# Moving the quantisation of the up and down weights from the end of the attention into the gate projection

## The chip, the cores and the metric

One core of one Trainium2 chip runs the whole program. The metric is the device time of the program in microseconds (us); the kernel before has a median of 633.62 us over three runs. Engines: PE multiplies matrices, DVE (VectorE) and ACT (ScalarE) work on tiles, POOL (GpSimd) does powers and starts the gathers, SP issues the other DMAs. Each engine takes its instructions strictly in the order of its program; engines wait for one another through semaphores.

## The reference, cut to what matters

A one-layer language-model tower over 2 x 2048 tokens of width 256:

```
h = base[x] + 2 * lora_A[x] @ lora_B
h = h + attn(layernorm(h))          # causal linear attention, 8 heads of 32, RMS norm, Wo
x = act_qdq(layernorm(h))           # one scale for the whole tensor: max|x| / 32767
up   = act_qdq(x @ lpbq(w_up).T);  gate = act_qdq(x @ lpbq(w_gate).T)
gate = act_qdq(gate * qdq_u16(sigmoid(gate)))
h = h + act_qdq(gate * up) @ lpbq(w_down).T
# lpbq: per block of 32 weights s = max|w| / 7, then round(w / s) * s
```

The three weights are 768 x 256 (gate, up) and 256 x 768 (down). `act_qdq` needs the largest value of a whole tensor, so the gate projection can't start before the last token has passed the attention.

## The kernel before, in words

**Stages.** The 4096 tokens make 32 tiles of 128 (TILES). The attention is a software pipeline over iterations i = -2 to 36, one tile entering in each; i below 8 and from 28 on are written out, the ones between are a counted loop (`run_pipeline`). In iteration i PE projects tile i to k, v and q (L1229 to L1249), forms scores of tile i-1 (L1267), turns tile i-3's normalised output o_n (L1316), does the outputs and the state of tile i-2 (L1340 to L1355), turns xn2 of tile i-4 (L1375), and multiplies tile i-3 with Wo (L1397). DVE makes o_n (L947) at the start of an iteration, from ACT's squares (L623) and DVE's sums (L1008 to L1013) of the iteration before and a power on POOL (L557, and L563 for the second norm). After the last tile the largest |x| gives the scale, and the gate projection runs over 8 groups of 512 tokens: in each, PE does 6 x 6 products of 128 x 512 (L1418 to L1423), ACT copies the banks out and quantises the next group's x, and DVE takes the low half of x (L1044) and the group's maxima (L1052). Then come two passes of the up projection, and the down projection.

**Weights of the feed-forward.** Each is quantised in place on DVE: block maxima; `rounded` = a multiplication by the reciprocal steps (L890) and a rounding (L895); then a second multiplication by the scaled steps (`times_step`, L890 again). PE turns two 128 x 128 pairs at a time into a PSUM bank (`turn_weights`, L1207), nine parts in all, three to a matrix; ACT copies the high half in f16 (`w_part`, L573) and DVE subtracts for the low half (`low_weights`, L937). Today `rounded` of up and gate runs at the end of iteration 1. The last multiplications come at iterations 31 (up), 32 (gate) and 34 (down), and down's rounding at 33, each between the masked scores and the sums of squares on DVE. The turns follow Wo's product in iterations 32, 33, 34, ACT's copies and DVE's low parts come first thing in the next one; down's low parts follow the scale of x. PE starts the gate projection only after all nine low parts.

**Order of work.** It is written out by hand: the place of a step in an engine's program is its place in time. A step at the end of DVE's iteration i stands ahead of everything of iteration i+1:

```
                if i in weight_steps:
                    weight_steps[i]()
```

Of the kernel before, what the change touches and what calls it, by code (L numbers as in the profile page):

```python
# [21 lines left out]
ALU = mybir.AluOpType  # L22
# [23 lines left out]
def lm_tower(nc, x, base, lora_a, lora_b, wq, wk, wv, wo, norm_w, w_gate, w_up, w_down, out):  # L46
# [27 lines left out]
    with ExitStack() as ctx:  # L74
        def sb(name, shape, dt=F32):
            return ctx.enter_context(nc.sbuf_tensor(name, shape, dt))
# [25 lines left out]
        scales = sb("scales", [P, 32])  # L102
        idx = sb("idx", [P, TILES], I32)
# [43 lines left out]
        xn2 = in_big([2, D])  # L147

# [17 lines left out]
        ffn_nat = in_x(3 * KD * FF)  # L166
        quant32 = quant[:].bitcast(F32)
        xn2_t = quant32[:, 0:KD * TILES * P].rearrange("p (k n) -> p k n", k=KD)
        attn_nat = quant32[:, KD * TILES * P:KD * TILES * P + 4 * KD * D].rearrange(
            "p (w k n) -> p w k n", w=4, k=KD)  # L170
        x16 = quant[:, 2 * KD * TILES * P:2 * KD * TILES * P + 2 * KD * GW].rearrange(
            "p (s k n) -> p s k n", s=2, k=KD)
        NBLK = 3 * KD * FF // QBLOCK
        blk = big[:, big_at[0]:big_at[0] + 3 * NBLK].rearrange("p (a b) -> p a b", a=3)
        idx_rows = big[0:TILES, big_at[0] + 3 * NBLK:big_at[0] + 3 * NBLK + P]
        idx_raw = big[0:TILES, big_at[0] + 3 * NBLK + P:big_at[0] + 3 * NBLK + 2 * P].bitcast(I32)

# [208 lines left out]
        def w_part(n, low):  # L386

            which, k = n // 3, 2 * (n % 3)
            if which == 2:
                return (down_hi, down_lo)[low][:, k:k + 2, :]  # L390
            return ((up_hi, up_lo), (gate_hi, gate_lo))[which][low][:, :, k * P:(k + 2) * P]
# [31 lines left out]
        def _(sp):  # L423
# [8 lines left out]
            for n, w in enumerate((w_up, w_gate, w_down)):  # L432
                width = KD * FF
                sp.dma_start(ffn_nat[:, n * width:(n + 1) * width].rearrange("p (k n) -> p k n", n=w.shape[1]),
                             w.rearrange("(k p) n -> p k n", p=P)).then_inc(ffn_w_loaded, 16)
# [135 lines left out]
        def _(act):  # L571
# [99 lines left out]
            gate_group(0, 1)  # L671
            gate_group(1, 0)
            with act.Fori(1, GROUPS // 2 - 1) as q:
                for s in range(2):
                    gate_group(q * 2 + s, 1 - s)
            gate_group(GROUPS - 2, 1)
# [85 lines left out]
        def _(dve):  # L762
# [87 lines left out]
            blocks = ffn_nat.rearrange("p (b q) -> p b q", q=QBLOCK)  # L850
            step, rstep, fstep = blk[:, 0], blk[:, 1], blk[:, 2]
# [5 lines left out]
            def block_maxima(w):  # L857
                return dve.tensor_reduce(of(w, step), of(w, blocks), AX.X, ALU.max, apply_absolute_value=True)
# [29 lines left out]
            def times_step(w, s):  # L888

                return dve.tensor_tensor(of(w, blocks), of(w, blocks),  # L890
                                         of(w, s).unsqueeze(2).to_broadcast([P, NBLK // 3, QBLOCK]), ALU.mult)

            def rounded(w):
                link(times_step(w, rstep))
                link(dve.tensor_scalar(ffn_nat[:, w * KD * FF:(w + 1) * KD * FF],  # L895
                                       ffn_nat[:, w * KD * FF:(w + 1) * KD * FF], ROUNDER, -ROUNDER,
                                       ALU.add, ALU.add))

            weight_steps = {-1: first_maxima, 0: last_maxima, 1: pick_matrix_maxima, 2: matrix_scales}
# [33 lines left out]
            def low_weights(i):  # L933

                for n in weights_due(i):
                    dve.wait_ge(ffn_w_hi, n + 1)
                    dve.tensor_tensor(w_part(n, 1), w_bank(n), w_part(n, 0), ALU.subtract).then_inc(ffn_w_lo, 1)  # L937

            def iteration(g, u):
                i = GT * g + u if fixed(g) else None  # L940
                if i != TILES + 3:
                    low_weights(None if i is None else i - 1)
# [96 lines left out]
            low_weights(TILES + 2)  # L1039
# [21 lines left out]
            low_x(1, 1)  # L1061
            group_max(0)
            low_x(2, 0)
            group_max(1)
            with dve.Fori(1, GROUPS // 2 - 1) as q:
                for s in range(2):
                    low_x(q * 2 + (s + 1), 1 - s)
                    group_max(q * 2 + s)
            low_x(GROUPS - 1, 1)
            group_max(GROUPS - 2)  # L1070
# [3 lines left out]
            scale_of(absmax[:, 0:HALVES + 1], gate_max, HALVES + 1, (S_X, FROM_F16[:, 1:2]), S_GATE, C_GATE)  # L1074
# [20 lines left out]
            def silu_half(q, s):  # L1095
                c = s
                last = fixed(q) and SLOTS * q + c == HALVES - 1
                if half_due(q, c):
                    up_half(q, c)
                    if last:  # L1100
                        largest_per_row(up_absmax[:], up_seen, GROUPS * MF, (S_X, FROM_F16[:, 0:1]))
# [59 lines left out]
        def _(pe):  # L1161
# [33 lines left out]
            def turn_weights(n):  # L1195

                which, k0 = n // 3, 2 * (n % 3)
                nat = ffn_nat[:, which * KD * FF:(which + 1) * KD * FF]
# [16 lines left out]
            def iteration(g, u):  # L1215
# [184 lines left out]
                for n in weights_due(i):  # L1400

                    pe.wait_ge(ffn_w_quantised, n // 3 + 1)
                    pe.wait_ge(probs_ready, 2 * TILES)
                    if n >= HG:
                        pe.wait_ge(ffn_w_lo, n - HG + 1)
                    turn_weights(n)
# [20 lines left out]
            pe.wait_ge(ffn_w_lo, 9)  # L1427
# [9 lines left out]
            run_groups(pe, gate_group, GROUPS)  # L1437
# [83 lines left out]
```

## Time and profile before

| | |
|---|---|
| median of three runs | 633.62 us (631.16 to 636.12) |
| the profiled execution | 634.61 us, span 632.3 us |
| mean granted clock of PE | 0.943 of full |
| busy: PE / DVE / ACT / POOL | 553.0 / 453.8 / 329.8 / 215.6 us |
| attention | to about 327 us of the span |
| first product of the gate projection | 332.06 us |
| end of the gate projection's products | about 398 us |

Times in the rows are us from the start of the span. A row of an engine's order of time gives start and length, engine, line, operation, output and inputs, and in brackets how long the engine was idle before it and what ended that. The granted clock is a share of TensorE's full speed: 1.00 is 2.4 GHz and 0.50 is 1.2 GHz. Matmuls are pipelined, so their lengths overlap.

### The profile page before, as it was taken

What the parts mean: (1) busy time and instruction counts of PE and PEld (TensorE: products, weight loads), DVE (VectorE), ACT (ScalarE), POOL (GpSimd) and SP (SyncE); (2) the same over time, 40 slices, a digit from 0 to 9 for tenths busy, and PEclk for the clock granted to TensorE, in tenths of its full rate; (3) what the DMA queues carried; (4) which work ended last, traced back from release to release, by engine and by line L of the source; (5) the groups of instructions that cost most, each with busy time, mean ns of one, the idle gap of its engine ahead of it and who ended that gap; (6) DMA issues with size and microseconds to landing.
All of it is one profiled execution on the core that took longest, in us unless ns stands there. A gap on an engine that the chain in (4) does not pass through costs nothing.

```text
span 632.3 us, 11429 instructions
## 1 busy us (share of the span) xinstructions
PE 553.0 (87%) x3914; PEld 367.8 (58%) x3914; DVE 453.8 (72%) x850; ACT 329.8 (52%) x481; POOL 215.6 (34%) x270
## 2 busy tenths in 40 slices
PE   3479999999999999998839999978886999749997
PEld 2247777777777777776724444433332444338886
DVE  2675888888787878888872555499999698845442
ACT  0322444444344444443334666799990777758770
POOL 7134777777777777755510000000000000000000
PEclk9966999999999999999769999979999999959999
DMA  7000111111111111100000000000000000022443
GB/s 239 13 18 10 35 34 29 34 35 31 28 34 34 34 34 34 34 18 19 9 18 0 0 0 0 2 0 1 0 0 0 0 1 0 0 67 72 134 135 126
DMA packets 18954, 20.69 MB, mean 33 GB/s; under 512 B 2760, under 2 KB 17648, under 8 KB 18928
## 3 DMA queue, kind: packets, MB, share of 16 engines
q1 hardware_dynamic: 16368, 16.02, 7.8%
q0 software_dynamic: 2560, 4.33, 2.8%
q8 instruction: 15, 0.25, 0.2%
q14 instruction: 11, 0.09, 0.1%
HBM read 11.95 MB, written 8.39 MB: 32 GB/s over the span
## 4 chain that ended last, share of the span: by engine, by line
PE 67%; issue 12%; DVE 9%; ACT 7%; POOL 3%; DVEq 1%; ACTq 0%; POOLq 0%
PE side_ps L1355 9%; PE scores_ps L1418 4%; PE side_ps L1423 3%; PE side_ps L1419 3%; PE side_ps L1418 3%; PE scores_ps L1419 3%; PE scores_ps L1423 3%; PE side_ps L1340 3%; PE scores_ps L1267 3%; PE side_ps L1397 3%; ACT big L573 3%; PE side_ps L1286 2%; ACT big L706 2%; PE side_ps L1348 2%; DVE big L1103 2%
## 5 line engine op out<-in xcount | busy, mean ns | idle before, releaser
L573 ACT ACTIVATE big<-side_ps 128x256 f16<-128x256 f32 (+5 forms) x169 | 66.4, 410 | 90.3 <-PE side_ps L1348 28.8
L573 ACT ACTIVATE quant<-big,scales 128x1536 int16<-128x1536 f32 (+2 forms) x48 | 74.9, 1562 | 14.9 <-DVE scales L797 14.9
L573 ACT ACTIVATE big<-side_ps,scales 128x256 f32<-128x256 f32 x96 | 38.9, 472 | 48.7 <-PE side_ps L1233 47.7
L1355 PEld LDWEIGHTS side_ps<-big 128*128 128x128 f32 x512 | 63.1, 201 | 0.0
L1355 PE MATMUL side_ps<-big 128*128 128x33 f32 x512 | 63.0, 279 | 0.0
L557 POOL TENSOR_TENSOR onorm<-meansq,minus_half 128x8 f32<-128x8 f32 x32 | 52.8, 1651 | 24.1 <-DVE meansq L1013 24.1
L1085 DVE TENSOR_REDUCE absmax<-big 128x1 f32<-128x1536 f32 (+1 forms) x32 | 55.8, 1746 | 0.0
L921 DVE TENSOR_SCALAR big<-big,meanvar,rstd 128x256 f32 (+1 forms) x64 | 39.1, 610 | 14.2 <-POOL rstd L563 8.1
L1418 PE MATMUL side_ps<-xregion,up_hi 128*128 (+1 forms) x96 | 38.3, 399 | 8.0 <-DVE up_absmax L1092 8.0
L1267 PE MATMUL scores_ps<-big 32*128 32x128 f32 x512 | 44.7, 322 | 0.0
L984 DVE TENSOR_TENSOR big<-scores_ps,xregion 128x512 f32<-128x512 f32 x64 | 43.3, 680 | 0.0
L1418 PE MATMUL scores_ps<-xregion,up_hi 128*128 (+1 forms) x96 | 36.4, 380 | 6.0 <-DVE up_absmax L1092 6.0
L1419 PE MATMUL side_ps<-xregion,up_lo 128*128 (+1 forms) x96 | 38.3, 399 | 0.0
L573 ACT ACTIVATE xregion<-quant 128x1536 f16<-128x1536 int16 (+2 forms) x24 | 32.2, 1341 | 10.6 <-PE side_ps L1490 5.6
L1419 PE MATMUL scores_ps<-xregion,up_lo 128*128 (+1 forms) x96 | 36.4, 379 | 0.0
L623 ACT ACTIVATE big<-side_ps 128x264 f32<-128x264 f32 x32 | 12.5, 392 | 45.1 <-PE side_ps L1355 45.1
L517 POOL DMA_INDIRECT big<-in_L_tok_base_weight,idx_slot x32 | 34.0, 1061 | 5.8 <-issue 4.7
L1267 PEld LDWEIGHTS scores_ps<-big 32*128 32x128 f32 x512 | 32.2, 189 | 4.9 <-issue 0.7
L1138 DVE TENSOR_TENSOR xregion<-quant,xregion 128x1536 f16<-128x1536 int16 x16 | 15.3, 959 | 26.1 <-ACT xregion L573 26.1
L517 POOL DMA_INDIRECT big<-in_L_tok_lora_A,idx_slot x32 | 30.2, 943 | 9.7 <-issue 9.7
L927 DVE SCALAR_TENSOR_TENSOR big<-side_ps,big 128x256 f16<-128x256 f32 x64 | 27.0, 422 | 8.3 <-ACT big L573 5.4
L1103 DVE SCALAR_TENSOR_TENSOR big<-big,quant 128x1536 f32<-128x1536 int32 (+1 forms) x16 | 28.0, 1752 | 6.4 <-ACT big L573 6.4
(168 smaller groups left out, 1400.0 us busy)
## 6 DMA issues: line engine op xcount, KB each, us to landing
h_kept<-big SPq DMA_DIRECT2D x32, 128.0 KB
xregion<-h_kept SPq DMA_DIRECT2D x8, 512.0 KB, 3.9
out_h<-xregion SPq DMA_DIRECT2D x16, 256.0 KB, 2.3
xregion<-in_L_ffn_w_up SPq DMA_DIRECT2D x1, 768.0 KB
xregion<-in_L_ffn_w_gate SPq DMA_DIRECT2D x1, 768.0 KB
xregion<-in_L_ffn_w_down SPq DMA_DIRECT2D x1, 768.0 KB
big<-in_L_tok_base_weight,idx_slot POOLq DMA_INDIRECT x32, 2.9
big<-in_L_tok_lora_A,idx_slot POOLq DMA_INDIRECT x32, 2.4
```

The source lines that it names most:

```text
L517: pool.indirect_dma_start(dst[:, n], None, table, bass.IndirectOffsetOnAxis(ap=idx_slot[:, n:n + 1], axis=0)).then_inc(gathered[n], 16)
L557: pool.tensor_tensor(onorm[:, c % 2], meansq[:, c % 2], minus_half[:], ALU.pow).then_inc(onorm_ready, 1)
L573: return act.activation(dst, src, ACT.Copy, scale=scale)
L921: dve.tensor_scalar(dst[:, c % 2:c % 2 + 1], h_all[:, at(g * GT + c, 1), :], meanvar[:, c % 2, which, 0:1], rstd[:, c % 2, which:which + 1 ...
L984: dve.tensor_tensor(probs[:, (u - 1) % 2, r].rearrange("p r n t -> p r (n t)"), scores_ps[:, r, 0:NG * P], causal.rearrange("p (r n) -> p ...
L1085: dve.tensor_reduce(absmax[:, at(q * SLOTS + c, 1)], half_of(big, q, c), AX.X, ALU.max, apply_absolute_value=True).then_inc(done, 1)
L1103: dve.scalar_tensor_tensor(out=half_of(big, q, c), in0=half_of(big_steps, q, c), scalar=QMAX_SIG, in1=half_of(quant, q, c), op0=ALU.min, o ...
L1267: last = pe.matmul(scores_ps[:, r, n * P:(n + 1) * P], qkt_ring[rows, (u - 1) % GT, NG + n], qkt_ring[rows, (u - 1) % GT, n], start=True, ...
L1355: last = pe.matmul(lo_bank[:, h * DV:(h + 1) * DV], probs[:, c % 2, h % HG, h // HG], v_ring[:, c % GT, h], start=False, stop=(h == H - 1) ...
L1418: pe.matmul(bank, hi[:, k, cols], xh[:, k, xs], start=(k == 0), stop=False)
L1419: pe.matmul(bank, lo[:, k, cols], xh[:, k, xs], start=False, stop=False)
L1423: last = pe.matmul(bank, hi[:, k, cols], xl[:, k, xs], start=False, stop=(k == KD - 1))
```

## The change

The matrices are numbered gate, up, down instead of up, gate, down. At iteration 1 nothing is rounded any more. Gate is rounded and scaled at the end of iteration 3 (`quantised(0)`, three linked operations on 128 x 1536), and turned at iteration 32. Up is rounded and scaled on DVE after the low half of x of group 1 of the gate projection, down after that of group 2. Their six parts are turned on PE in pairs after groups 2, 3 and 4, in two banks that the projection leaves free, and copied by ACT and DVE at the end of their group. PE now starts the gate projection after three low parts, and the up projection after all nine. Up's and down's natural weights lie in the region `quant`, the attention's natural weights in `big`, the scaled block steps in a tile of their own. DVE's, ACT's and part of PE's loops over groups are written out.

```
+        up_nat = quant32[:, nat_at:nat_at + KD * FF]
+        down_nat = quant32[:, nat_at + KD * FF:nat_at + 2 * KD * FF]
+        ffn_nat = (gate_nat, up_nat, down_nat)
...
         def w_bank(n):
-            return banks[n % HG].rearrange("p (k n) -> p k n", k=2)
+            bank = banks[n] if n < 3 else (banks[HG - 1], turn_bank)[n % 2]
+            return bank.rearrange("p (k n) -> p k n", k=2)
         def weights_due(i):
-            w = -1 if i is None else i - TILES
-            return range(3 * w, 3 * w + 3) if 0 <= w < 3 else range(0)
+            return range(3) if i == TILES else range(0)
+        FIRST_LATE = 2
+        def weights_after(n):
+            late = n - FIRST_LATE if fixed(n) else -1
+            return range(3 + 2 * late, 5 + 2 * late) if 0 <= late < 3 else range(0)
...
 ACT, gate_group(n):
                 keep(n, 0)
                 quantise_x(n + 1, s)
                 keep(n, 1)
+                for k in weights_after(n):
+                    act.wait_ge(ffn_w_turned, k + 1)
+                    copy(w_part(k, 0), w_bank(k)).then_inc(ffn_w_hi, 1)
...
 DVE:
             def pick_matrix_maxima():
                 pick_largest(3, spare_scores)
-                rounded(0)
-                rounded(1)
...
+            def quantised(w):
+                rounded(w)
+                times_step(w, fstep).then_inc(ffn_w_quantised, 1)
-            weight_steps = {-1: first_maxima, 0: last_maxima, 1: pick_matrix_maxima, 2: matrix_scales}
+            weight_steps = {-1: first_maxima, 0: last_maxima, 1: pick_matrix_maxima, 2: matrix_scales,
+                            3: lambda: quantised(0)}
...
-                if i == TILES + 1:
-                    rounded(2)
-                elif i in (TILES - 1, TILES, TILES + 2):
-                    times_step(min(i - (TILES - 1), 2), fstep).then_inc(ffn_w_quantised, 1)
...
-            low_weights(TILES + 2)
...
+            for n in range(GROUPS - 1):
+                low_x(n + 1, (n + 1) % 2)
+                if n < 2:
+                    quantised(n + 1)
+                group_max(n)
+                low_weights(weights_after(n))
...
 PE:
-            pe.wait_ge(ffn_w_lo, 9)
+            pe.wait_ge(ffn_w_lo, 3)
...
-            run_groups(pe, gate_group, GROUPS)
+            def late_weights(n):
+                for k in weights_after(n):
+                    pe.wait_ge(ffn_w_quantised, k // 3 + 1)
+                    if k >= 5:
+                        pe.wait_ge(ffn_w_lo, k - 1)
+                    turn_weights(k)
+            for n in range(FIRST_LATE + 3):
+                gate_group(n)
+                late_weights(n)
+            with pe.Fori(FIRST_LATE + 3, GROUPS) as k:
+                gate_group(k)
+            pe.wait_ge(ffn_w_lo, 9)
```

## Rows read from the trace of the kernel before

**Rows 1.** Busy time by stretch: stretch, length, engines' busy time (instructions), PE clock, DMA, GB/s

```profile
80.00:100.00 20.00, 19.92 (x191) 15.54 (x190) 16.62 (x49) 8.99 (x26) 15.62 (x20) 1.00 0.12 34
...
360.00:380.00 20.00, 19.67 (x92) 8.55 (x90) 9.76 (x8) 11.90 (x10) 0.00 (x0) 1.00 0.00 0
```

**Rows 2.** Chain that ended last, iteration 4: start, us, engine, tile, line

```profile
68.03 0.31 PE side_ps L1316 x2
...
72.91 0.66 PE side_ps L1397 x6
```

**Rows 3.** DVE's order of time, iteration 1 and the end of iteration 3

```profile
43.48 1.74 DVE L890 TENSOR_TENSOR xregion<-xregion,big 128x1536 f32<-128x1536 f32 x1
45.26 0.96 DVE L895 TENSOR_SCALAR xregion<-xregion 128x1536 f32<-128x1536 f32 x1
...
49.48 0.42 DVE L958 TENSOR_TENSOR big<-big,side_ps 128x256 f32<-128x256 f32 x1 [0.47 <-PE side_ps L1286]
...
67.23 0.15 DVE L915 TENSOR_SCALAR vareps<-meanvar 128x1 f32<-128x1 f32 x1
67.43 0.42 DVE L947 TENSOR_TENSOR big<-side_ps,onorm 128x256 f32<-128x256 f32 x1
```

**Rows 4.** POOL's order of time, iterations 30, 31 and 33

```profile
286.30 0.76 POOL L553 TENSOR_TENSOR big<-big 128x264 f32<-128x264 f32 x1
...
293.52 2.14 POOL L553 TENSOR_TENSOR big<-big 128x264 f32<-128x264 f32 x1
...
315.94 1.65 POOL L557 TENSOR_TENSOR onorm<-meansq,minus_half 128x8 f32<-128x8 f32 x1 [0.64 <-DVE meansq L1013]
```

**Rows 5.** DVE's order of time, iterations 31, 33 and 34

```profile
292.81 2.25 DVE L890 TENSOR_TENSOR xregion<-xregion,big 128x1536 f32<-128x1536 f32 x1
294.98 0.71 DVE L1008 TENSOR_SCALAR denom<-big 128x8 f32<-128x8 f32 x1
...
314.74 0.60 DVE L1008 TENSOR_SCALAR denom<-big 128x8 f32<-128x8 f32 x1
...
318.97 0.42 DVE L947 TENSOR_TENSOR big<-side_ps,onorm 128x256 f32<-128x256 f32 x1
```

**Rows 6.** ACT's order of time, the squares of iterations 31 and 33

```profile
293.94 0.39 ACT L623 ACTIVATE big<-side_ps 128x264 f32<-128x264 f32 x1 [1.31 <-PE side_ps L1355]
...
313.05 0.39 ACT L623 ACTIVATE big<-side_ps 128x264 f32<-128x264 f32 x1 [1.31 <-PE side_ps L1355]
```

**Rows 7.** PE's order of time, iterations 32 to 34

```profile
298.46 0.69 PE L1316 MATMUL side_ps<-ident,big 128*128 128x128 f32 x2 [3.00 <-DVE big L947]
...
300.70 3.46 PE L1355 MATMUL side_ps<-big 128*128 128x33 f32 x16
...
304.44 1.49 PE L1397 MATMUL side_ps<-xregion,big 128*128 128x256 f16 x6
...
309.97 0.44 PE L1316 MATMUL side_ps<-ident,big 128*128 128x128 f32 x2 [1.79 <-DVE big L947]
...
311.15 1.87 PE L1355 MATMUL side_ps<-big 128*128 128x33 f32 x16
...
313.10 0.82 PE L1397 MATMUL side_ps<-xregion,big 128*128 128x256 f16 x6
313.76 1.47 PE L1207 MATMUL scores_ps<-ident,xregion 128*128 128x128 f32 x12
319.44 0.69 PE L1316 MATMUL side_ps<-ident,big 128*128 128x128 f32 x2 [4.21 <-DVE big L947]
```

**Rows 8.** Busy time by stretch, iterations 32 and 33

```profile
298.50:305.50 7.00, 7.00 (x33) 6.63 (x34) 5.24 (x9) 1.55 (x4) 2.98 (x3) 0.50 0.01 2
310.00:315.20 5.20, 5.20 (x46) 4.92 (x46) 4.51 (x6) 2.28 (x6) 3.31 (x2) 1.00 0.00 0
```

**Rows 9.** DVE's order of time, the gate projection's groups 1 and 6

```profile
349.39 0.69 DVE L1044 TENSOR_TENSOR xregion<-quant,xregion 128x1024 f16<-128x1024 int16 x1 [4.03 <-ACT xregion L573]
...
389.83 0.69 DVE L1044 TENSOR_TENSOR xregion<-quant,xregion 128x1024 f16<-128x1024 int16 x1 [3.89 <-ACT xregion L573]
```

More of the change, by code:

```diff
@@ L147, in lm_tower @@
         xn2 = in_big([2, D])
+        attn_nat = in_big([4, KD, D])
         xreg32 = xregion[:].bitcast(F32)
@@ L390, in w_part @@
                 return (down_hi, down_lo)[low][:, k:k + 2, :]
-            return ((up_hi, up_lo), (gate_hi, gate_lo))[which][low][:, :, k * P:(k + 2) * P]
+            return ((gate_hi, gate_lo), (up_hi, up_lo))[which][low][:, :, k * P:(k + 2) * P]
         def w_bank(n):
-            return banks[n % HG].rearrange("p (k n) -> p k n", k=2)
+            bank = banks[n] if n < 3 else (banks[HG - 1], turn_bank)[n % 2]
+            return bank.rearrange("p (k n) -> p k n", k=2)
         def weights_due(i):
-            w = -1 if i is None else i - TILES
-            return range(3 * w, 3 * w + 3) if 0 <= w < 3 else range(0)
+            return range(3) if i == TILES else range(0)
[3 more added lines that the diff above has]
+            return range(3 + 2 * late, 5 + 2 * late) if 0 <= late < 3 else range(0)
         def attn_w_part(n, low):
@@ L431, in _ @@
                              norm_w.rearrange("(d o) -> d o", o=1)).then_inc(attn_w_loaded, 16)
-            for n, w in enumerate((w_up, w_gate, w_down)):
-                width = KD * FF
-                sp.dma_start(ffn_nat[:, n * width:(n + 1) * width].rearrange("p (k n) -> p k n", n=w.shape[1]),
+            for nat, w in zip(ffn_nat, (w_gate, w_up, w_down)):
+                sp.dma_start(nat.rearrange("p (k n) -> p k n", n=w.shape[1]),
                              w.rearrange("(k p) n -> p k n", p=P)).then_inc(ffn_w_loaded, 16)
@@ L670, in _ @@
                 act.wait_ge(h2_stored[n], 16 * (TILES // GT))
[L671 to L676, printed above, removed]
+            for n in range(GROUPS - 1):
+                gate_group(n, (n + 1) % 2)
             keep(GROUPS - 1, 0)
@@ L846, in _, with blocks @@
                                          ).then_inc(attn_w_lo, 1)
-            blocks = ffn_nat.rearrange("p (b q) -> p b q", q=QBLOCK)
-            step, rstep, fstep = blk[:, 0], blk[:, 1], blk[:, 2]
+            step, rstep, fstep = blk[:, 0], blk[:, 1], block_scales[:]
+            def blocks(w):
+                return ffn_nat[w].rearrange("p (b q) -> p b q", q=QBLOCK)
             def of(w, values):
@@ L857, in block_maxima @@
             def block_maxima(w):
-                return dve.tensor_reduce(of(w, step), of(w, blocks), AX.X, ALU.max, apply_absolute_value=True)
+                return dve.tensor_reduce(of(w, step), blocks(w), AX.X, ALU.max, apply_absolute_value=True)
             def first_maxima():
@@ L894, in rounded @@
                 link(times_step(w, rstep))
[L895 to L899 removed]
+                link(dve.tensor_scalar(ffn_nat[w], ffn_nat[w], ROUNDER, -ROUNDER, ALU.add, ALU.add))
+            def quantised(w):
[3 more added lines that the diff above has]
+                            3: lambda: quantised(0)}
             dve.wait_ge(consts_ready, 1)
@@ L931, in _, with low_weights @@
             o_bank = lo_bank[:, 0:H * DV].rearrange("p (h d) -> p h d", h=H)
-            def low_weights(i):
-                for n in weights_due(i):
+            def low_weights(parts):
+                for n in parts:
                     dve.wait_ge(ffn_w_hi, n + 1)
@@ L940, in iteration @@
                 i = GT * g + u if fixed(g) else None
-                if i != TILES + 3:
-                    low_weights(None if i is None else i - 1)
+                low_weights(weights_due(None if i is None else i - 1))
                 c = u - 3
@@ L1060, in _ @@
             low_x(0, 0)
[L1061 to L1070, printed above, removed]
+            for n in range(GROUPS - 1):
+                low_x(n + 1, (n + 1) % 2)
[3 more added lines that the diff above has]
+                low_weights(weights_after(n))
             set_max(GROUPS - 1, 0)
@@ L1197, in turn_weights @@
                 which, k0 = n // 3, 2 * (n % 3)
-                nat = ffn_nat[:, which * KD * FF:(which + 1) * KD * FF]
+                nat = ffn_nat[which]
                 for a in range(2):
```

22 lines of the change are left out of this document (10 added, 12 removed).

## The prediction

> **What bounds the kernel now.** I read the stretches of the span first, then the chain of waits, then each engine's order of time around the three places that the diff touches. Two stretches of 20 us give the frame [rows 1]: in the steady attention PE is busy 19.92 of 20 us and DVE 16.62, in the gate projection PE 19.67 for 92 products. PE bounds both; its instructions run in program order, and so does every other engine. So a change costs where it makes PE wait, and gains where PE waits today. There are three such places.
>
> The head of the attention. At iteration 4 the chain goes straight on to PE's two turns of o_n (L1316) at 68.03, and the product with Wo (L1397) begins at 72.91 [rows 2]. DVE makes that o_n (L947) at 67.43, right behind the last step of iteration 3 (L915 at 67.23) and with no idle time of its own [rows 3]. Nothing lies between.
>
> The end of the attention. Here PE does wait: 3.00 us, 1.79 us and 4.21 us ahead of the turns of iterations 32, 33 and 34, each time for DVE's o_n [rows 7], and its granted clock is 0.50 behind the first of these waits and 1.00 behind the second, which are the levels of 1.2 and 2.4 GHz [rows 8].
>
> The gate projection. DVE sits idle for 4.03 us, later 3.89 us, in each group; the six groups from the second on (first and last row shown) are 40.44 / 5 = 8.09 us apart [rows 9], and 36 products at 19.67 / 92 = 0.214 us [rows 1] make 7.70, so PE has 0.39 us of slack in a group, spent in waiting for ACT's x.
>
> **Part 1: the head, a new stall.** Today iteration 1 rounds two matrices: one multiplication is 1.74, one rounding 0.96 [rows 3]. They end at 49.01 and the next instruction (L958 at 49.48) still waits for PE, so taking them out there gains nothing; PE is the cover, and it stays. In exchange iteration 3 gets the whole of gate's work (multiply, round, multiply) behind L915, that is ahead of iteration 4's L947: 1.74 + 1 + 1.76 is 4.5 us if it runs alone, with 0.05 between linked steps. But POOL has its power for the second norm in that place. How the two engines meet is seen at iteration 31: POOL's L553 takes 2.14 beside the multiplication of 2.25 and 0.76 without one [rows 4, 5]; it ends 0.60 after that multiplication does. So I add one short POOL operation that slips in between two DVE steps, some 0.55: 5.1 us. The Trainium skill ("SBUF — State Buffer", "Who interferes with whom") says that DVE and GpSimd share one pair of ports as an exclusive lock, held for a whole instruction; by it the price is 5.1, without it 4.5, and the two rows of L553 agree with it.
>
> Behind the quantisation on DVE wait: o_n, therefore L1316 on PE, and with in-order issue all of PE. Its work ahead of L1316 in iteration 4 is as early as before, so the wait is the whole 5.1 us. PE is busy all the time afterwards, so nothing gives it back. Ends: 4.5 and 6.0 (a second POOL operation between). Moving POOL's two gathers of that iteration back by as much costs nothing: their tile is turned two iterations later, some 16 us.
>
> Part 1b, the clock. No row shows a wait in the steady attention. The nearest are those at the end: 3.00 us was followed by 0.50, 1.79 by 1.00 [rows 7, 8]. 5.1 lies beyond the first, so I take the fall. Its price: from L1316 to the end of L1397 took 304.44 + 1.49 - 298.46 = 7.47 us at 0.50 and 313.10 + 0.82 - 309.97 = 3.95 at 1.00, a ratio of 1.89. The same stretch in the head is 72.91 + 0.66 - 68.03 = 5.54 [rows 2], so 0.89 x 5.54 = **4.9 us**. Ends: 0 (no fall), and 9.8 if a second such stretch runs at half rate.
>
> **Part 2: the end of the attention, the gain.** Only gate's turns stay, at iteration 32, with its three copies and low parts at 33. Gone are the multiplications of 31, 32 and 34, rounding and multiplication at 33, and the turns, copies and low parts of two matrices. What of this is on the path:
> - Iteration 31: squares are ready at 293.94 + 0.39 = 294.33 [rows 6], but DVE is in L890 until 295.06 and then waits for POOL; L1008 ends at 295.69 [rows 5] and would end at 294.5. **1.15 us**.
> - Iteration 32: the wait of 3.00 shrinks to 1.85, nearest to the 1.79 that kept full clock. So 7.47 becomes 3.95: **3.5 us** (other end 0).
> - Iteration 33: squares ready at 313.44 [rows 6], L1008 ends at 315.34, would at 313.65: 1.7. The power ends at 315.94 + 1.65 = 317.59 [rows 4] and o_n starts at 318.97, because gate's low parts stand ahead of it: 1.35 more. Together **3.0 us**. In the new kernel gate's low parts stand ahead of o_n an iteration earlier, in the place of up's, which is as today.
> - Against it: at iteration 33 PE, now fast through the turns (12 in 1.47 [rows 7]), waits longer for the same low parts. I follow them: products done, ACT's copies, three low parts and o_n, and come to a wait of some 2.9 us, nearest to the 3.00 that lost the clock. Up to the last product of L1355, which is what the squares wait for, that costs (300.70 + 3.46 - 298.46) - (311.15 + 1.87 - 309.97) = 5.70 - 3.05 = **2.65 us** [rows 7]. Other end 0.
> Sum: 1.15 + 3.5 + 3.0 - 2.65 = **5.0 us gained**. Ends 4.15 (clock lost at 32, kept at 33) and 7.65 (kept at both). The turns of down and its parts behind iteration 34 lie beside ACT's first quantisation of x, and taking them away gains nothing.
>
> **Part 3: the gate projection, the bill.** Twenty-four turns (8 after each of groups 2, 3, 4) at 1.47 / 12 = 0.12 [rows 7] are 0.98 us a time on PE, less the slack of 0.39: 3 x 0.59 = 1.8 us. On DVE up's and down's 4.5 us each meet an idle time of 4.03: DVE comes to the low part of x for group 2 0.5 us late, and PE has its first four products (0.86) as a cushion of which it already uses most (the low part of x ends at 349.39 + 0.69, just behind the group's start); I take 0.5 us once. For group 3 the second 4.5 leave it about level, since group 3 starts later by the turns. ACT's six copies lie beside the next group's products, and so do the low parts, of which two stand ahead of the next maxima. Sum **2.3 us** lost, ends 1.5 and 4 (PE waiting at both groups and behind each change between turns and products). Written-out loops in place of the counted ones change neither engine's work; I put zero, ends -0.5 and +0.5.
>
> DMA: the same three loads in another order, all waited for together; the place of the four attention matrices moves; nothing on a path.
>
> **Sum.** +5.1 + 4.9 - 5.0 + 2.3 = **+7.3 us** on the profiled execution's 634.61, 641.9. That execution lies 1.0 above the median of 633.62, so the forecast is 640.9.
>
> **Rivals.**
> - **A, the stall without the clock.** PE keeps full rate through the new wait: +5.1 - 5.0 + 2.3 = +2.4, 636.0; with full clock at both tail iterations (7.65) -0.25, 633.4. For it: the granted clock changes at points that the program doesn't set. Against: 5.1 is well beyond the 3.00 that lost it. 0.15.
> - **B, the other side: the quantisation at iteration 3 is covered.** If PE had 5 us of other work ahead of L1316 there, or DVE stood that far ahead, the head would cost 0: -5.0 + 2.3 = -2.7, 630.9, and 628.3 with the best end of part 2. It decides from the point at which o_n is ready 5 us before PE asks for it. Against: L947 runs with no idle ahead of it and PE asks 0.2 us after its end. 0.10.
> - **C, the clock stays down for a second stretch**, as in the first iterations: +4.9 more, 645.8. 0.08.
>
> **Numbers.** Forecast 0.67, A 0.15, B 0.10, C 0.08. Within the forecast the end of the attention can give 2.65 more (638.2) or 0.85 less, the head and the gate 2 us either way. What a measurement tells from no change is about 1%, 6.3 us; the forecast's 7.3 lies just beyond it, so it holds cases of two kinds: about two thirds slower, one third within. Slower 0.67 x 0.66 + 0.08 = 0.52; faster only in B with everything else at its best, 0.05; the rest, 0.43, within 1%. Range 633 to 647: A's better end and C's middle are in, B and the tail of C are out. The forecast's own range is 637 to 644.
>
> **What would show it.** Right: DVE's three steps of gate between L915 and L947 at iteration 3, PE idle some 5 us ahead of the turns of iteration 4, granted clock 0.50 behind it; the first product of the gate projection only some 5 us later than today, not 5 us earlier; group distances of 8.7 us three times. Wrong: no idle time of PE around 68 us, a tail that shortens by over 8 us, or a gate projection longer by over 4.

## The result and the profile after

The changed kernel takes 637.61 us (median of 20 runs) against 631.67 us for the kernel before (20 runs): ratio 1.0084, 95% interval 1.0055 to 1.0112, some 5.3 us slower. Forecast was +7.3. A ratio leaves out runs over 1.5% above their kernel's fastest, which here are three of e2's thirteen (its profiled one of 640.6 us among them) and two of e4's twelve. The two profiled executions seem to say less: span 633.0 us against 632.3. To see why, each trace is cut at PE's own marks: the first product of the projections of iterations 0, 4 and 8 (L1229), the product with Wo of iteration 31 (L1397), the first gate product (L1418), and ACT's first quantisation of gate. The marks of the changed kernel stand in PE's and ACT's order of time (start and length in us, engine, line, operation, output and inputs, count, idle time before it and what ended it; the lines are shifted, L1233 is L1229 of before, L1401 is L1397, L1420 is L1418):

```profile
24.72 0.58 PE L1233 MATMUL side_ps<-xregion,big 128*128 128x512 f16 x1 [0.56 <-ACT big L584]
...
60.06 0.39 PE L1233 MATMUL side_ps<-xregion,big 128*128 128x512 f16 x1
...
102.36 0.38 PE L1233 MATMUL side_ps<-xregion,big 128*128 128x512 f16 x1
...
298.58 0.82 PE L1401 MATMUL side_ps<-xregion,big 128*128 128x256 f16 x6
...
330.70 0.58 PE L1420 MATMUL scores_ps<-xregion,gate_hi 128*128 128x512 f16 x1 [3.18 <-ACT xregion L584]
...
404.51 1.58 ACT L584 ACTIVATE quant<-big,scales 128x1536 int16<-128x1536 f32 x1 [3.27 <-DVE scales L807]
```

The same marks of the kernel before:

```profile
24.63 0.58 PE L1229 MATMUL side_ps<-xregion,big 128*128 128x512 f16 x1 [0.56 <-ACT big L573]
...
65.26 0.39 PE L1229 MATMUL side_ps<-xregion,big 128*128 128x512 f16 x1
...
97.68 0.38 PE L1229 MATMUL side_ps<-xregion,big 128*128 128x512 f16 x1
...
293.99 0.82 PE L1397 MATMUL side_ps<-xregion,big 128*128 128x256 f16 x6
...
332.06 0.58 PE L1418 MATMUL scores_ps<-xregion,gate_hi 128*128 128x512 f16 x1 [3.18 <-ACT xregion L573]
...
403.46 1.58 ACT L573 ACTIVATE quant<-big,scales 128x1536 int16<-128x1536 f32 x1 [3.27 <-DVE scales L797]
```

The stretches between the marks, in us, for all traces of this study (differences of such rows; "rest" runs from the last mark to the end of the span; e5, e6, e10 and e11 ran once, for their trace):

| trace | iterations 0-3 | 4-7 | 8-31 | end of attention | gate projection | rest |
|---|---|---|---|---|---|---|
| before | 40.62 | 32.43 | 196.31 | 38.07 | 71.40 | 228.83 |
| before, again (e10) | 36.79 | 32.43 | 196.32 | 36.73 | 71.69 | 229.03 |
| changed | 35.34 | 42.30 | 196.22 | 32.12 | 73.81 | 228.45 |
| changed, again (e11) | 33.34 | 42.31 | 196.23 | 32.15 | 73.79 | 228.45 |
| e1_split | 33.98 | 40.72 | 196.35 | 35.74 | 74.47 | 228.78 |
| e2_fill | 42.05 | 36.73 | 196.22 | 35.46 | 73.12 | 230.51 |
| e3_early | 42.19 | 32.28 | 196.22 | 32.22 | 73.56 | 228.32 |
| e4_head_only | 36.09 | 41.31 | 196.82 | 38.17 | 71.86 | 226.65 |
| e5_turns_twice | 33.80 | 42.31 | 196.20 | 32.11 | 76.44 | 228.87 |
| e6_spread | 33.84 | 42.33 | 196.21 | 32.09 | 73.61 | 228.61 |
| e8_spread_end2 | 38.24 | 32.85 | 196.18 | 33.29 | 73.91 | 228.73 |
| e7_ends_filled | 41.34 | 33.10 | 196.17 | 29.77 | 71.32 | 228.52 |
| e9_best | 38.03 | 32.28 | 196.22 | 29.29 | 70.74 | 230.24 |

Between the first two traces the change adds 9.87 in iterations 4 to 7, takes 5.95 off the end of the attention, adds 2.41 to the gate projection and takes 0.47 elsewhere: +5.86, close to the measured difference. What hides it in the spans is the first column. In iterations 0 to 3 PE has the same instructions in the changed kernel, its repeat, e1, e2, e5 and e6, and they take from 33.34 to 42.05 us; the kernel before takes 40.62 and 36.79. The busy time by stretch (stretch, length, busy time of PE, its weight loads, DVE, ACT, POOL, then PE's granted clock, DMA share, GB/s), of the changed kernel and then of e2, has the reason, a granted clock of 0.86 against 0.68:

```profile
24.72:60.06 35.34, 29.25 (x207) 18.88 (x208) 22.49 (x54) 10.68 (x29) 13.38 (x18) 0.86 0.05 13
```

```profile
24.65:66.70 42.05, 36.09 (x207) 24.05 (x208) 22.07 (x54) 10.97 (x29) 13.42 (x18) 0.68 0.04 11
```

So most of that column is the chance of the clock, and it favoured the changed kernel's trace by 5.3 us. Not all of it need be chance: the seven traces whose iteration 1 still rounds a matrix (before, e10, e3, e4, e7, e8, e9) take 36.09 to 42.19, and five of the six without take less than any of them, 33.34 to 35.34. What may lie behind that stands below under "Nothing gained at iteration 1".

**The head.** DVE's order of time at the end of iteration 3, then POOL's and PE's of the same stretch, all of the changed kernel; they answer [rows 3], [rows 4] and [rows 2]:

```profile
62.03 0.15 DVE L929 TENSOR_SCALAR vareps<-meanvar 128x1 f32<-128x1 f32 x1
62.11 1.75 DVE L901 TENSOR_TENSOR xregion<-xregion,big 128x1536 f32<-128x1536 f32 x1
63.89 0.96 DVE L906 TENSOR_SCALAR xregion<-xregion 128x1536 f32<-128x1536 f32 x1
64.89 1.76 DVE L901 TENSOR_TENSOR xregion<-xregion,block_scales 128x1536 f32<-128x1536 f32 x1
66.56 0.41 DVE L960 TENSOR_TENSOR big<-side_ps,onorm 128x256 f32<-128x256 f32 x1
```

```profile
62.27 2.62 POOL L574 TENSOR_TENSOR rstd<-vareps,minus_half 128x1 f32<-128x1 f32 x1
```

```profile
67.04 0.69 PE L1320 MATMUL side_ps<-ident,big 128*128 128x128 f32 x2 [4.20 <-DVE big L960]
...
71.47 3.46 PE L1359 MATMUL side_ps<-big 128*128 128x33 f32 x16
```

The three steps run with no idle time between L929 and o_n (L960), and PE waits 4.20 us for it. Behind the wait the sixteen products of L1359 take 3.46 us, the length they had at half rate [rows 7]. The busy time by stretch says the same (columns as above):

```profile
60.00:62.80 2.80, 2.80 (x29) 1.64 (x27) 2.52 (x8) 1.21 (x4) 2.19 (x2) 1.00 0.14 47
67.00:79.00 12.00, 11.96 (x53) 9.48 (x54) 6.00 (x18) 2.35 (x7) 4.63 (x7) 0.50 0.04 13
```

1.00 ahead of the wait, 0.50 for twelve us behind it.

**The end of the attention.** PE's order of time in the changed kernel, against [rows 7]:

```profile
302.04 0.44 PE L1320 MATMUL side_ps<-ident,big 128*128 128x128 f32 x2 [1.98 <-DVE big L960]
...
303.21 1.87 PE L1359 MATMUL side_ps<-big 128*128 128x33 f32 x16
...
305.17 0.82 PE L1401 MATMUL side_ps<-xregion,big 128*128 128x256 f16 x6
...
309.81 0.44 PE L1320 MATMUL side_ps<-ident,big 128*128 128x128 f32 x2 [2.52 <-DVE big L960]
...
310.99 3.06 PE L1359 MATMUL side_ps<-big 128*128 128x33 f32 x16
...
317.72 0.69 PE L1320 MATMUL side_ps<-ident,big 128*128 128x128 f32 x2 [1.91 <-DVE big L960]
```

The wait of iteration 32 fell from 3.00 to 1.98 and full rate held (1.87); that of iteration 33 grew from 1.79 to 2.52, and the clock fell inside the sixteen products (3.06 in place of 1.87).

**The gate projection.** DVE's low parts of x for groups 2 and 3 (L1052), PE's wait for the first of them, and PE's turns (L1211) behind group 2:

```profile
349.18 0.68 DVE L1052 TENSOR_TENSOR xregion<-quant,xregion 128x1024 f16<-128x1024 int16 x1
...
357.55 0.68 DVE L1052 TENSOR_TENSOR xregion<-quant,xregion 128x1024 f16<-128x1024 int16 x1
```

```profile
349.92 0.60 PE L1425 MATMUL scores_ps<-xregion,gate_hi 128*128 128x512 f16 x2 [0.20 <-DVE xregion L1052]
...
356.83 0.60 PE L1211 MATMUL side_ps<-ident,quant 128*128 128x128 f32 x4
357.27 0.60 PE L1211 MATMUL scores_ps<-ident,quant 128*128 128x128 f32 x4
357.71 0.38 PE L1420 MATMUL scores_ps<-xregion,gate_hi 128*128 128x512 f16 x1
```

DVE has lost the idle time that it had there [rows 9], and PE waits 0.20 us for it once. The distances between the first products of successive groups, 0 to 8 (from the rows of that line), are 10.12, 7.87, 9.03, 8.64, 8.64, 8.04, 8.05 and 7.78 us, against 9.49, 8.05, 8.09, 8.13, 8.08, 8.09, 8.05 and 7.78 before.

### The profile page after: what moved, and what is told of

It is laid out like the page before. It is cut to its first block, busy times and chain, and to the rows that moved or that the text cites. A ratio compares the mean times of both kernels' runs of the same rounds, so it can differ in the third digit from the quotient of the medians.

```text
span 633.0 us, 11337 instructions
## 1 busy us (share of the span) xinstructions
PE 549.6 (87%) x3914; PEld 364.6 (58%) x3914; DVE 451.3 (71%) x850; ACT 328.9 (52%) x481; POOL 211.7 (33%) x270
## 3 DMA queue, kind: packets, MB, share of 16 engines
q0 software_dynamic: 2560, 4.33, 2.7%
## 4 chain that ended last, share of the span: by engine, by line
PE 65%; issue 12%; DVE 11%; ACT 7%; POOL 3%; DVEq 1%; ACTq 0%; POOLq 0%
PE side_ps L1359 9%; PE side_ps L1344 3%; PE scores_ps L1420 3%; PE scores_ps L1425 3%; PE scores_ps L1421 3%; PE side_ps L1420 3%; PE side_ps L1421 3%; PE side_ps L1425 3%; PE side_ps L1401 3%; PE scores_ps L1271 3%; ACT big L584 3%; PE side_ps L1290 2%; PE side_ps L1352 2%; ACT big L716 2%; DVE big L1107 2%
## 5 line engine op out<-in xcount | busy, mean ns | idle before, releaser
L1359 PE MATMUL side_ps<-big 128*128 128x33 f32 x512 | 62.6, 278 | 0.0
L1359 PEld LDWEIGHTS side_ps<-big 128*128 128x128 f32 x512 | 62.6, 199 | 0.0
L1420 PE MATMUL side_ps<-xregion,up_hi 128*128 (+1 forms) x96 | 38.3, 399 | 8.4 <-DVE up_absmax L1096 8.4
L1420 PE MATMUL scores_ps<-xregion,up_hi 128*128 (+1 forms) x96 | 36.4, 380 | 6.0 <-DVE up_absmax L1096 6.0
L584 ACT ACTIVATE xregion<-quant 128x1536 f16<-128x1536 int16 (+1 forms) x24 | 32.2, 1341 | 10.1 <-PE side_ps L1504 5.2
L971 DVE TENSOR_TENSOR big<-big,side_ps 128x256 f32 (+1 forms) x32 | 13.5, 421 | 28.3 <-PE side_ps L1290 28.3
L553 POOL TENSOR_TENSOR rstd<-vareps,minus_half 128x1 f32<-128x1 f32 x32 | 18.1, 565 | 44.2 <-DVE vareps L929 44.0
```

The source lines that it names most:

```text
L584: return act.activation(dst, src, ACT.Copy, scale=scale)
L1359: last = pe.matmul(lo_bank[:, h * DV:(h + 1) * DV], probs[:, c % 2, h % HG, h // HG], v_ring[:, c % GT, h], start=False, stop=(h == H - 1) ...
L1420: pe.matmul(bank, hi[:, k, cols], xh[:, k, xs], start=(k == 0), stop=False)
```

## The experiments

**e1_split.** The three steps of gate behind three iterations.

```
-                            3: lambda: quantised(0)}
+                            3: lambda: link(times_step(0, rstep)),
+                            4: lambda: link(dve.tensor_scalar(ffn_nat[0], ffn_nat[0], ROUNDER, -ROUNDER, ...)),
+                            5: lambda: times_step(0, fstep).then_inc(ffn_w_quantised, 1)}
```

> The three steps of gate's quantisation stand at the ends of iterations 3, 4 and 5, one each, instead of all three behind iteration 3. Theory (a wait of PE, and behind it a clock that falls): DVE's work ahead of o_n is the same in sum, so PE still waits some 4.2 us, but in three waits of at most 1.75, and the granted clock stays at 1.00; some 5 us less than the changed kernel, +1 us on the kernel before (ratio 0.999 to 1.004). Rival (the wait alone is the price, the clock costs nothing since PE catches up): as the changed kernel, +5 to +6 us (ratio 1.008).

Measured 1.0116 (1.0048 to 1.0184), and 40.72 us in iterations 4 to 7. The expectation was wrong in one point. The waits are short, as expected (PE's order of time):

```profile
62.91 0.44 PE L1323 MATMUL side_ps<-ident,big 128*128 128x128 f32 x2 [1.53 <-DVE big L963]
85.44 0.44 PE L1323 MATMUL side_ps<-ident,big 128*128 128x128 f32 x2 [1.42 <-DVE big L963]
```

but the first of them lost the clock all the same (busy time by stretch):

```profile
60.00:62.80 2.80, 1.38 (x22) 0.97 (x20) 2.63 (x5) 1.20 (x3) 2.73 (x2) 1.00 0.15 50
65.00:73.00 8.00, 8.00 (x37) 6.96 (x37) 3.92 (x12) 1.58 (x5) 4.17 (x6) 0.50 0.04 11
```

The middle step, at the end of iteration 4, was then hidden behind the slow PE, so of the 40.72 - 32.43 = 8.29 us over the kernel before 1.53 + 1.42 = 2.95 us are waits, and 5.3 us remain for the clock. A short wait is no protection. The rival (no price of the clock) gave a total inside the interval, but by another way: the clock's price is there, the split did not remove it. e2 decides.

**e2_fill.** The wait stays, PE is kept busy in it.

```
+                if i == 4:
+                    for _ in range(36):
+                        pe.matmul(spare_scores, wq_t[:, 0, 0, 0:P], wkv_t[:, 0, 0, 0:D], start=True, stop=True, ...)
```

> The changed kernel, and on PE 36 products of 256 columns into an unused half bank ahead of the turns of o_n in iteration 4; their result is not used. They take 36 x 0.11 = 3.9 us at full clock, inside the wait of 4.2. Theory (wait plus clock): o_n comes as late as before, the granted clock stays at 1.00 behind it, 5 us less than the changed kernel, +1 us on the kernel before (0.999 to 1.004). Rival (wait alone): +5 to +7 us. If the wait is shorter than 3.9 us in some executions, the products add up to 1 us there.

Measured 0.9981 (0.9941 to 1.0021). PE's order of time, then the busy time by stretch:

```profile
69.31 4.09 PE L1316 MATMUL scores_ps<-xregion 128*128 128x256 f16 x36
73.67 0.44 PE L1324 MATMUL side_ps<-ident,big 128*128 128x128 f32 x2 [0.27 <-DVE big L960]
```

```profile
69.00:73.00 4.00, 4.00 (x43) 3.49 (x40) 3.93 (x3) 0.41 (x2) 3.69 (x3) 1.00 0.04 12
73.70:80.00 6.30, 6.26 (x52) 5.09 (x53) 4.89 (x14) 2.35 (x7) 3.19 (x6) 1.00 0.04 5
```

DVE is as late as before, PE asks for o_n at the same place in its order, and the granted clock stays at 1.00. Iterations 4 to 7 take 36.73 us: 4.30 over the kernel before, the wait alone. The rest of the 9.87, 5.57 us, was the clock. Shown, not argued. The trace is of a run of 640.6 us; it is long in iterations 0 to 3 (42.05) and in the rest (230.51), not in this stretch.

**e4_head_only.** The kernel before with the move of gate alone.

```
                 rounded(0)
-                rounded(1)
+            def gate_now():
+                rounded(1)
+                link(times_step(1, fstep))
+            weight_steps = {..., 2: matrix_scales, 3: gate_now}
-                elif i in (TILES - 1, TILES, TILES + 2): ...
+                elif i == TILES - 1:
+                    times_step(0, fstep).then_inc(ffn_w_quantised, 2)
+                elif i == TILES + 2:
+                    times_step(2, fstep).then_inc(ffn_w_quantised, 1)
```

> The kernel before, with gate alone rounded and scaled behind iteration 3 (not rounded at iteration 1, not scaled at iteration 32); up, down, the end of the attention and the gate projection as before. Theory (wait plus clock): +9 us on the kernel before (+7.5 to +11, ratio 1.012 to 1.017); the end of the attention hardly changes, as iteration 32's multiplication ended before the squares were ready. Rival (wait alone): +4 us (1.006). Rival (head costs nothing, the loss of the changed kernel lies in the gate projection): 0.

Measured 1.0077 (1.0029 to 1.0124), +4.9 us, below the expectation, whose lower end (1.012) the interval just reaches; the trace has +8.88 in iterations 4 to 7, as expected, 4.32 of it the wait, and an end of the attention as before (38.17). So the place of the loss is shown by the trace, its mean size less sharply. Why the runs show less than the trace stays open; the rounding that this kernel takes out of iteration 1 may give something back there.

**e3_early.** The head undone: gate rounded at iteration 1 again, scales and last multiplication in iteration 2 ahead of the sums of squares.

```
                 pick_largest(3, spare_scores)
+                rounded(0)
...
-            weight_steps = {..., 1: pick_matrix_maxima, 2: matrix_scales, 3: lambda: quantised(0)}
+            weight_steps = {..., 1: pick_matrix_maxima}
...
+                if i == 2:
+                    matrix_scales()
+                    times_step(0, fstep).then_inc(ffn_w_quantised, 1)
                 c = u - 2
```

> Undoes the head alone: gate is rounded at the end of iteration 1 again, and the scales and gate's last multiplication stand in iteration 2 ahead of the sums of squares, where DVE waits for PE. The rest is the changed kernel. Theory: no wait of PE at iteration 4, the head costs 0 to 1.5 us, and what remains is the end of the attention (-5) and the gate projection (+2.3): -3 us on the kernel before (-4.5 to -1.2, ratio 0.993 to 0.998). Rival (the end of the attention gains less than it seems, its gain in the one trace being chance): +1 to +3 us (1.002 to 1.005).

Measured 1.0005 (0.9963 to 1.0047). Iterations 4 to 7 are back at 32.28, the end of the attention stays short at 32.22, the gate projection long at 73.56. The loss of the head is gone; of the gain that should be left only a part can be in the ratio, whose interval reaches the expected range at its edge. Whether the steps in iteration 2 cost PE something when the clock is already up there is open: in this trace PE ran much of iterations 0 to 3 at half rate (42.19 us), which hides them.

**e5_turns_twice.** `for a in range(2)` in the turns becomes `for a in (range(2) if n < 3 else (0, 1, 0, 1))`.

> The changed kernel with every turn of up and down made twice on PE into the same place (48 in place of 24, the results the same). Read from the length of the gate projection alone (first product to the first instruction of the next stage; 71.40 us before, 73.81 in the changed kernel's trace). Theory (the bill is PE's turns on a chain that PE bounds): 24 x 0.11 = 2.6 us more, 76.4 us. Rival (the bill is DVE's lateness for the low part of x): unchanged, 73 to 74.5 us.

Measured 76.44 us, as expected: the distances of groups 2 to 4 become 9.90, 9.52 and 9.52, each 0.87 or 0.88 more, which is 8 x 0.11 (the eight extra turns behind a group). PE's turns are on the path, one for one.

**e6_spread.** One part behind each of groups 1 to 6.

```
-            late = n - FIRST_LATE if fixed(n) else -1
-            return range(3 + 2 * late, 5 + 2 * late) if 0 <= late < 3 else range(0)
+            return range(n + 2, n + 3) if fixed(n) and 1 <= n < GROUPS - 1 else range(0)
...
-            for n in range(FIRST_LATE + 3):
+            for n in range(GROUPS):
...
-            with pe.Fori(FIRST_LATE + 3, GROUPS) as k:
-                gate_group(k)
```

> The changed kernel with the six late parts turned one at a time behind groups 1 to 6, instead of in pairs behind 2, 3 and 4; PE's, ACT's and DVE's loops follow. Read from the length of the gate projection. Theory (each group has 0.3 to 0.4 us of slack on PE, a pair uses it three times, single parts six times): 6 x (0.44 - 0.35) = 0.5 us over the kernel before instead of 1.8, plus the wait for DVE once: 72 to 72.8 us. Rival (each change between turns and products costs by itself): 74 us or more.

Measured 73.61 us: nearer to the rival's number, but not for its reason. The distances from group 1 on are 8.22, 8.24, 8.97, 8.21, 8.21, 8.21 and 7.77: five of the six single parts cost 0.12 to 0.17 us, little more than the 0.09 that the expectation had. The third has PE waiting for DVE, which now takes up's low part ahead of the next low part of x (PE's order of time):

```profile
357.32 0.61 PE L1424 MATMUL scores_ps<-xregion,gate_hi 128*128 128x512 f16 x2 [0.59 <-DVE xregion L1051]
```

and group 0 still starts at half rate (10.15). Both causes are tried next.

**e8_spread_end2 and e7_ends_filled.** e8 is e6 with gate rounded at iteration 1 and its last multiplication at the end of iteration 2. e7 adds to e8 products whose result is not used:

```
+            def keep_warm(n, w):
+                for _ in range(n):
+                    pe.matmul(scores_ps[:, HG - 1, NG * P:], w[:, 0:P], w[:, 0:2 * P], start=True, stop=True, ...)
+                keep_warm({TILES: 12, TILES + 1: 16, TILES + 2: 16}.get(i, 0), wkv_t[:, 0, 0])
                 c = u - 3                      # the turns of o_n
+                keep_warm(16 if i == TILES + 3 else 0, wkv_t[:, 0, 0])
                 c = u - 4                      # the turns of xn2
...
+            pe.wait_ge(ffn_w_lo, 3)
+            keep_warm(8, gate_hi[:, 0])
             spread_largest()
-            pe.wait_ge(ffn_w_lo, 3)
+            keep_warm(24, gate_hi[:, 0])
```

> As e6_spread, and the head mended in another way than e3_early: gate is rounded at the end of iteration 1 as in the kernel before, the scales stay at the end of iteration 2 and gate's last multiplication (1.75 us) follows them there. Theory: PE asks for iteration 3's o_n about 1 us after DVE could have it, so the head costs 0.8 us; iterations 4 to 7 take 32.4 us as in the kernel before; the end of the attention gains 2.5 to 6, the gate projection costs 1: -3 us on the kernel before (ratio 0.991 to 0.999). Rival (a short wait in the head loses the clock as well, as 1.53 us did in e1_split): iterations 4 to 7 take 36 us or more, ratio 1.000 to 1.005.

> As e8_spread_end2, and PE gets products of 256 columns whose result is not used (into half a bank that nobody reads): 12, 16, 16 and 16 in its waits of iterations 32 to 35, 8 and 24 around the largest |x|. Theory (the clock that falls in the waits at the end of the attention is worth 2.65 to 3.5 us there and 2 us at the start of the gate projection): the granted clock stays at 1.00 from iteration 31 into the gate projection, the stretch from iteration 31's product with Wo to the first gate product takes 29 to 31 us (38.07 before, 32.12 in the changed kernel's trace), the gate projection 70 to 71.5; -6 us on the kernel before (0.986 to 0.994). Rival (these waits are set by POOL, DVE and ACT, and PE's clock is not on that chain): no change against e8_spread_end2.

e8: 0.9983 (0.9945 to 1.0021), no difference shown. Iterations 4 to 7 take 32.85, but iteration 3 has a wait of 1.82 us, over twice what I expected, and the clock fell behind it (PE's order of time, then the busy time by stretch):

```profile
54.59 0.44 PE L1323 MATMUL side_ps<-ident,big 128*128 128x128 f32 x2 [1.82 <-DVE big L963]
```

```profile
57.50:63.00 5.50, 5.50 (x27) 4.79 (x27) 2.73 (x8) 1.16 (x3) 2.96 (x4) 0.50 0.00 0
```

So the rival's mechanism came about one iteration before the place that it named: iteration 3 takes 12.46 us, in the changed kernel's trace 8.17. e7: 0.9895 (0.9837 to 0.9952). The end of the attention takes 29.77 us (e8 33.29), the gate projection 71.32 (e8 73.91), its group 0 7.85 in place of e8's 10.45. The clock did not hold throughout, as expected: it was 0.50 from 319.7 to 323.0, around the largest |x|, and back at 1.00 before the first gate product at 324.18. PE's order of time in e7:

```profile
302.82 1.91 PE L1224 MATMUL scores_ps<-xregion 128*128 128x256 f16 x16
305.50 0.44 PE L1329 MATMUL side_ps<-ident,big 128*128 128x128 f32 x2 [0.77 <-DVE big L963]
...
306.68 1.87 PE L1368 MATMUL side_ps<-big 128*128 128x33 f32 x16
```

At iteration 33 the products of L1368 take 1.87 us where the changed kernel's took 3.06. The clock was on that chain, and the rival (no change against e8) is out.

**e9_best.** e7, with DVE's low parts behind the next low part of x, and 12 products ahead of iteration 3's o_n.

```
                 low_x(n + 1, (n + 1) % 2)
+                low_weights(weights_after(n - 1))
                 if n < 2:
                     quantised(n + 1)
                 group_max(n)
-                low_weights(weights_after(n))
+            low_weights(weights_after(GROUPS - 2))
...
-                keep_warm({TILES: 12, ...
+                keep_warm({3: 12, TILES: 12, ...
```

> As e7_ends_filled, with two edits: DVE takes the low parts of late weights behind the next low part of x instead of ahead of it, and PE gets 12 unused products ahead of iteration 3's o_n as well. Theory: the one long distance of the gate projection (8.97 us, group 3) falls to 8.3, the projection from 71.3 to 70.7 us; the wait of 1.82 us at iteration 3 no longer takes the clock down, iterations 4 to 7 stay at 32.4 to 33. Ratio 0.983 to 0.992 on the kernel before. Rival (the long distance comes from changing matrices, not from DVE's order): 71.3 us.

Measured 0.9869 (0.9817 to 0.9922), 624.45 us: clear of both kernels, and level with e7 (624.81). The long distance fell from 8.98 in e7 to 8.38 and the projection to 70.74, as expected; iterations 4 to 7 take 32.28. Ahead of iteration 3's o_n a wait of 0.51 us is left, and iteration 3 takes 9.87 us (e7 13.58).

**e10 and e11.** Both kernels unchanged, for a second trace.

> The kernel before once more, for a second trace. Theory (the difference of the two traces ahead of iteration 4, 40.62 us before and 35.34 after from the first product of iteration 0, is the chance of the clock and no work of the change): this stretch takes anything from 34 to 42 us here; iterations 4 to 7 take 32.4, the end of the attention 35 to 38.5, the gate projection 71 to 72 us. Rival (the change shortens iterations 0 to 3): 40 to 41 us again.

> The changed kernel once more, for a second trace. Theory: iterations 4 to 7 take 41 to 43 us again (wait of 4.2 and a clock at half), the gate projection 73 to 74.5; the end of the attention 32 to 36, by the place at which the clock falls. Rival (the fall of the clock in the head was chance): iterations 4 to 7 take 36.7 us.

Measured: the rows "again" of the table. Iterations 4 to 7 repeat within 0.01 us in both kernels, the gate projection within 0.3; iterations 0 to 3 do not. In e10 the end of the attention shows that the place of the fall moves too (PE's order of time):

```profile
295.17 0.44 PE L1316 MATMUL side_ps<-ident,big 128*128 128x128 f32 x2 [3.00 <-DVE big L947]
296.35 2.91 PE L1355 MATMUL side_ps<-big 128*128 128x33 f32 x16
```

The same wait of 3.00 us as in [rows 7], but the turns behind it still run at full rate (0.44, there 0.69).

## Why the prediction was right, step by step

**The wait at iteration 4** was where it was put, for the reason that was given: 4.20 us forecast as 5.1. The POOL operation of 0.55 that I let slip in between two DVE steps did the opposite: DVE's steps ran on without idle time, and POOL's power took 2.62 us (0.54 in the kernel before), until 64.89, just behind the end of the rounding at 64.85. The Trainium skill ("SBUF — State Buffer", "Who interferes with whom") describes an exclusive lock; the trace agrees that the later engine stands still, but here DVE took its second step first, so the price fell on POOL, which nobody waited for. That DVE held the ports from one step to the next is read from these times; no row shows the ports. Even the lower end, 4.5, was too high: the steps put o_n off by 66.56 - 62.03 - 0.20 = 4.33 us, and the 0.2 us between o_n and PE's turns, which the prediction names under rival B, were left out of the sum.

**The clock behind it** was forecast at 4.9 and cost 5.57 (42.30 - 36.73, the changed kernel against e2). The two errors nearly cancel: 10.0 forecast for the head, 9.87 in the trace.

**Nothing gained at iteration 1** holds for the trace that it was read from, where PE ran at half rate there (granted clock 0.50 from 42.8 to 50.0). It does not hold in e10, the same kernel, where the clock was back at 1.00 from 47.8 on: DVE goes from its second rounding straight to the next instruction, and PE waits for that (DVE's order of time, then PE's):

```profile
48.64 0.96 DVE L895 TENSOR_SCALAR xregion<-xregion 128x1536 f32<-128x1536 f32 x1
49.64 0.42 DVE L958 TENSOR_TENSOR big<-big,side_ps 128x256 f32<-128x256 f32 x1
```

```profile
50.11 0.72 PE L1340 MATMUL side_ps<-big 128*128 128x132 f32 x4 [0.49 <-DVE big L958]
```

In e11, the changed kernel, with 1.00 granted from 39.0 to 45.2, DVE waits for PE in that place:

```profile
45.26 0.42 DVE L971 TENSOR_TENSOR big<-big,side_ps 128x256 f32<-128x256 f32 x1 [2.87 <-PE side_ps L1290]
```

The two matrices take 49.60 - 44.08 = 5.5 us on DVE, so at full rate they would stick out of this idle time by some 2.6 us (an estimate from e10 and e11). The cover that the prediction counted on was PE's slow clock, and taking the roundings out there gains between nothing and some 2.6 us. How much of it is in the mean can't be separated under the column's spread of 9 us.

**The end of the attention** was forecast at 5.0 with the clock kept at iteration 32 and lost at 33. So it went in the changed kernel's trace, which gained 5.95. The wait ahead of iteration 32 shrank by 1.02 (forecast 1.15); iteration 32's stretch took 305.17 + 0.82 - 302.04 = 3.95 us, exactly the full-rate value; at 33 the loss up to the last product of L1359 was 310.99 + 3.06 - 309.81 - 3.05 = 1.2 and not 2.65, since the clock fell only inside that stretch. The ends of the range were too narrow: with the clock lost earlier, e1 and e2 took 35.74 and 35.46, 2.3 and 2.6 under the first trace of before, and before itself has 36.73 in e10. Over the eight traces with this end (changed twice, e1, e2, e3, e5, e6, e8) the mean is 33.1, over three of before (before, e10, e4) 37.7: 4.5 us is the fair size, and the 5.0 was a little lucky, since it chose one of several places at which the clock can fall.

**The gate projection** was forecast at 2.3 and cost 2.41 in the pair of traces, but with another make-up. From group 1 on the distances sum to 58.05 against 56.27: 1.8 us for the turns and DVE's one wait of 0.20 (I had 1.8 + 0.5). Eight turns took 0.88 (e5) where I had 0.98, and the slack was 0.88 - (8.64 - 8.09) = 0.33 where I had 0.39, which nearly cancels. The other 0.6 is group 0, which starts at half rate in both kernels and here stayed there longer (before, then changed; 0.84 and 0.77 granted):

```profile
332.06:341.55 9.49, 9.39 (x36) 3.75 (x37) 0.85 (x2) 3.54 (x3) 0.00 (x0) 0.84 0.00 0
```

```profile
330.70:340.80 10.10, 10.10 (x36) 3.92 (x36) 0.66 (x2) 3.54 (x3) 0.00 (x0) 0.77 0.01 2
```

That I had not listed. It is no fixed price: group 0 took 9.83 and 10.10 in the second pair (e10 and e11), and 9.43 in e2. With the clock up, in e7, it takes 7.85. So the agreement of 2.3 with 2.41 is partly luck.

**Rivals.** A (no fall of the clock) is out by e2's contrast and by both traces of the changed kernel; B (the quantisation covered) by the wait itself, which stands in both traces; C (half rate for a second stretch, 9.8 for the clock) did not come about: it cost 5.57.

**The sum and the signs.** The sizes above add up to 9.87 - 4.5 + 2.4 - 0.5 (elsewhere) = +7.3 us, as forecast; the runs show +5.3 (3.5 to 7.1). The 2 us between them are not shown to be anything; the term put at nothing, iteration 1, has the right sign and could be that large. With +0.8% the time lies within 1%, to which the prediction gave 0.43, less than the 0.52 for slower. Of its signs, DVE's three steps, PE's wait, the clock of 0.50 and the three long group distances came (9.03, 8.64 and 8.64 for 8.7). The first gate product did not come 5 us later but 1.4 us earlier (330.70 against 332.06), by the clock of iterations 0 to 3; counted from the first product of iteration 4 it came 270.64 - 266.80 = 3.8 us later.

## What to carry to other kernels

Work moved off one latency chain lands on another engine's in-order queue: look at what stands behind the new place, and whether the engine that waits for it is the bound. Where that engine is PE, a wait can cost twice, once as itself and once as the clock behind it; here a few unused products in the waits bought most of the second part back (e2, e7, e9). Cover that was read from a stretch at half rate may be gone when the same stretch runs at full rate. And before two traces of one execution each are compared, cut them at marks of the same work: here a stretch whose instructions on PE are the same differed by 8.7 us between two traces (e2 and e11).

## What the runs showed of the hardware that was not expected

The length of a wait does not tell whether PE's clock falls. 1.53 us of idle in e1 and 1.82 in e8 lost it, 1.42 in e1, 1.79 [rows 7] and 1.98 did not, 2.52 lost it only inside the products of L1359, over 1 us after PE had resumed, and the same 3.00 us of e10 and of [rows 7] lost it at different points of what followed. So PE work whose code is the same took 33.3 to 42.1 us in iterations 0 to 3, by the point at which the granted clock rose and fell there. What a wait did under full rate in one trace is no bound for the next execution.
